# Row sums from the exponential, spread by GpSimd, and first-layer products in fours: one core of attention and token work

**Trace summary.** How to read it: one execution, slowest core, us unless ns; L and a number is a source line. 1 busy time by engine, 2 the same in 40 slices (tenths; PEclk the granted TensorE clock), 3 DMA queues, 4 the chain that set the end, 5 groups by cost and what they waited for, 6 DMA issues and landing times. The chain is left out here.

```text
span 2741.8 us, 93584 instructions
## 1 busy us (share of the span) xinstructions
PE 2408.7 (88%) x37584; PEld 1488.3 (54%) x37584; DVE 1770.1 (65%) x5444; ACT 1655.9 (60%) x3262; POOL 456.0 (17%) x458
## 2 busy tenths in 40 slices
PE   4889899898739999999976879999999999999955
PEld 3666666666513333333322227777777777777731
DVE  3666666666556888888842237777777776777722
ACT  3777777777536666666641226666666666666610
POOL 4122221111001121212221001111111111111100
PEclk8999999999959999999995789999999999999976
DMA  5322232222210111111118872334343333333369
GB/s 110 98 79 80 76 89 71 64 70 72 64 46 33 39 61 55 62 58 43 46 54 180 232 181 79 103 97 107 97 107 97 104 99 98 102 98 107 90 200 338
DMA packets 349358, 266.40 MB, mean 97 GB/s; under 512 B 102898, under 2 KB 312435, under 8 KB 347315
## 3 DMA queue, kind: packets, MB, share of 16 engines
q1 hardware_dynamic: 337362, 235.46, 30.8%
q0 software_dynamic: 2880, 16.78, 2.6%
q10 hardware_dynamic: 8704, 8.39, 0.9%
HBM read 147.50 MB, written 113.11 MB: 95 GB/s over the span
## 5 line engine op out<-in xcount | busy, mean ns | idle before, releaser
L1523 DVE COPY wf<-ps_w 128x512 f32<-128x512 f32 x1024 | 659.0, 686 | 272.0 <-PE ps_w L1417 266.8
L1488 ACT COPY wf<-ps_w 128x512 f32<-128x512 f32 x1024 | 572.3, 592 | 333.5 <-PE ps_w L1414 333.4
L1434 PE MATMUL ps_y<-wf,u_w 128*32 128x128 f32 x16384 | 554.1, 276 | 0.2 <-issue 0.2
L697 PE MATMUL ps_f<-h_sb,w2t 128*128 128x512 f32 x1024 | 513.1, 621 | 20.1 <-ACT h_sb L763 20.1
L1434 PEld LDWEIGHTS ps_y<-wf,u_w 128*32 128x32 f32 x16384 | 417.8, 110 | 54.2 <-issue 1.2
L763 ACT ACTIVATE h_sb<-ps_h 128x512 f32<-128x512 f32 x512 | 278.7, 594 | 157.4 <-PE ps_h L690 157.4
L1414 PE MATMUL ps_w<-v_w,mst 54*128 54x128 bf16 x4096 | 331.2, 219 | 6.9 <-ACT wf L1488 1.3
L1417 PE MATMUL ps_w<-v_w,mst 51*128 51x128 bf16 x4096 | 331.2, 219 | 0.0
L407 ACT ACTIVATE a_prob<-a_neg,a_nmax 128x308 f32<-128x308 f32 x512 | 285.5, 558 | 63.6 <-DVE a_nmax L460 63.5
L1414 PEld LDWEIGHTS ps_w<-v_w,mst 54*128 54x128 bf16 x4096 | 230.5, 95 | 142.2 <-ACT wf L1488 96.0
L401 ACT COPY a_prob_t<-a_ps_t 128x384 f32<-128x384 f32 x512 | 241.4, 472 | 94.6 <-PE a_ps_t L325 94.6
(11 more groups left out here) (206 smaller groups left out, 3010.9 us busy)
## 6 DMA issues: line engine op xcount, KB each, us to landing
prod_d<-y_sb SPq DMA_DIRECT2D x128, 256.0 KB, 2.2
sig_d<-spec SPq DMA_DIRECT2D x16, 1024.0 KB, 11.1
a_sig<-sig_d SPq DMA_DIRECT2D x64, 256.0 KB, 3.4
y_t<-prod_d SPq DMA_DIRECT2D x256, 64.0 KB, 2.8
inv_d<-g_sb SPq DMA_DIRECT2D x128, 128.0 KB, 2.8
g_in<-inv_d SPq DMA_DIRECT2D x16, 1024.0 KB, 7.4
a_v_win<-v_d SPq DMA_DIRECT2D x256, 55.0 KB
a_x_tok<-in_x POOLq DMA_DIRECT2D x32, 256.0 KB, 4.0
```

The lines of the kernel that those rows point to most:

```text
L697: pe.matmul(ps_o[h][:, :], w2t[:, c, :], h_sb[u % 4][:, :], start=(c == 0), stop=(c == CHUNKS - 1)).then_inc(h_used, 1)
L1434: mm = pe.matmul(ps_y[q][32 * j:32 * j + 32, (s % 4) * 128:(s % 4 + 1) * 128], by, wf[u % 2][:, col:col + 2, :], start=(c == 0), stop=(c = ...
L1488: nc.scalar.copy(wf[u % 2][:, 0:128, EG * g:EG * g + EG], bank(n, 0)[:, :].rearrange("p (e c) -> p c e", e=EG)).then_inc(p_copied, 1)
L1523: dve.tensor_copy(wf[u % 2][:, 128:256, EG * g:EG * g + EG], bank(n, 1)[:, :].rearrange("p (e c) -> p c e", e=EG)).then_inc(q_copied, 1)
```

**Old kernel.**

| what | us |
|---|---|
| median of 3 timed runs | 2751.78 (2749.27 to 2754.53) |
| the profiled execution | 2743.54 |
| its span, first to last instruction | 2741.8 |
| PE busy | 2408.7 (88%) |
| DVE busy | 1770.1 (65%) |
| ACT busy | 1655.9 (60%) |
| POOL busy | 456.0 (17%) |
| mean granted TensorE clock | 0.938 of 2.4 GHz |

**Reference program.**

```
# x: (4, 64, 64, 128); gn, ln: group norm and layer norm without weights
x = x + attention(gn(x))      # 7x7 windows, 4 heads of 32 channels, relative bias,
                              # softmax over the 49 keys, projection
t = x.reshape(4, 4096, 128)
z = ln(t)                     # token phase
cp = cumprod(cos(z.reshape(4, 4096, 16, 8) + theta), axis=-1)
x1 = layernorm(z + concat([cp[..., -1:], cp[..., 1:]]), gamma1, beta1)
q = cos(phi) * cos(x1[..., :8])
ffn = relu(q @ w1.T + b1) @ w2.T + b2            # 2048 hidden units
t = t + layernorm(x1 + ffn, gamma2, beta2)
t = t + spectral(ln(t))       # causal convolution with 16 filters, a hard Gumbel choice
```

**Modification.** In attention the exponential writes each head's row sum as a second output (accum_out). DVE inverts the 128 x 4 sums, GpSimd spreads them to 128 x 128 (`widen`), PE turns them as one more transpose beside head 3's, and DVE copies head 3 and the turned sums together (`put_last`, in place of ACT's fourth `put`). `mix` is then one product. The products with ones are gone. Items are one a tile from tile 0 on, two chunks ahead instead of four; x has eight buffers instead of four; PRE runs in another order, with the transposes ahead of the weights' arrival, and DVE normalises the first two chunks.

In the token phase `hidden` makes four units at once on rows 0, 32, 64 and 96; h_sb has eight buffers; the next step's first four come before this step's last second-layer products; half 0 of the output is turned in its own step after unit 18; z2 has two buffers; ACT's additions stand up to one unit later; q is packed four times. Ahead of step 0 the first group's statistics and normalise come before the packing of the weights.

```
-    PRE = [("x", X) for X in range(ROWS)] + [("g", 0)] + [(w, X) for X in range(2) for w in "qkv"]
+    PRE = [("x", X) for X in range(ROWS)] + [("g", 0), ("k", 0), ("q", 0), ("k", 1), ("v", 0), ("v", 1), ("q", 1)]
     def items(T):
+        if tc < 3:
+            return [("vqk"[tc], G + 2)] if G + 2 < CHUNKS else []
+        if G < 3:
+            return [("x", ROWS + 2 * G), ("x", ROWS + 2 * G + 1)]
...
+            def widen(T):
+                pool.wait_ge(inverted, T + 1)
...
+                pool.tensor_copy(rs_w[T % 2][:, :].rearrange("p (h d) -> p h d", h=HEADS),
+                                 rs[:, :].rearrange("p (h a) -> p h a", a=1).to_broadcast([128, HEADS, HD])).then_inc(widened, 1)
...
+            for T in range(TILES + 1):
+                if T >= 1:
+                    widen(T - 1)
...
+                if T < TILES:
+                    if T % ACROSS == 1 and T // ACROSS + 3 < CHUNKS:
+                        normalise(T // ACROSS + 3)
...
             def turn(T, h):
...
+                if h == 3:
+                    pe.wait_ge(widened, T + 1)
+                    mm = pe.transpose(ps_t[h % 2][:, PARTS * 128:], rs_w[T % 2][:, :], ident[:, :])
...
-                for c in range(PARTS):
-                    n = min(KP, KEYS - c * KP)
-                    for g in range(HEADS):
-                        mm = pe.matmul(ps_o[g * HD:(g + 1) * HD, 128:256], ones[0:n, :],
...
-                nc.scalar.activation(prob[T % 2][h][:, 0:KEYS], neg[h][:, :], ACT.Exp, bias=nmax[:, h:h + 1], scale=-1.0).then_inc(expd, 1)
+                nc.scalar.activation(prob[T % 2][h][:, 0:KEYS], neg[h][:, :], ACT.Exp, bias=nmax[:, h:h + 1], scale=-1.0,
+                                     accum_out=sums[T % 2][:, h:h + 1]).then_inc(expd, 1)
...
             def mix(T):
-                dve.reciprocal(rs[:, :], ps_o[:, 128:256]).then_inc(inverted, 1)
...
+                dve.tensor_tensor(o_t[:, :], ps_o[:, 0:128], head_t(T % 2, HEADS, 0), ALU.mult).then_inc(mixed, 1)
+            def invert(T):
+                dve.wait_ge(expd, HEADS * T + HEADS)
...
+                dve.reciprocal(rs[:, :], sums[T % 2][:, :]).then_inc(inverted, 1)
+            def put_last(T):
+                dve.wait_ge(p_turned, HEADS * T + HEADS)
...
+                dve.tensor_copy(prob_t[T % 2][:, (HEADS - 1) * PARTS * 128:], ps_t[(HEADS - 1) % 2][:, :]).then_inc(last_put, 1)
...
                 if T < TILES:
+                    shift(T, 0)
+                if 0 <= T - 1 < TILES:
+                    invert(T - 1)
...
+            def hidden(p, g, j, warm):
...
+                for k in range(WAYS):
+                    u = WAYS * j + k
+                    if warm or j:
+                        pe.wait_ge(*rectified(g, u - WAYS))
+                    at = slice(TILE * k, TILE * k + ROWS)
+                    pe.matmul(ps_h[k][:, :], w1t[at, u % CHUNKS, :], q_t[p][at, (u // CHUNKS) * 512:(u // CHUNKS + 1) * 512], start=True, stop=True).then_inc(h_ready, 1)
...
             def step(p, g, ahead=True, behind=True, warm=True):
+                for j in range(UNITS // WAYS):
+                    if j + 1 < UNITS // WAYS:
+                        hidden(p, g, j + 1, warm)
+                    elif ahead:
+                        hidden(1 - p, g + 1, 0, True)
+                    for u in range(WAYS * j, WAYS * j + WAYS):
+                        second(g, u, warm)
+                        if behind and u == 2:
+                            turn_o(g - 1, 1, True)
+                        if u == 18:
+                            turn_o(g, 0, warm)
+                        if ahead and u == 25:
+                            turn_q(g + 1, True)
...
-                    if behind and u == 27:
+                    if behind and u == 28:
                         root(3, g - 1)
-                    if ahead and u == 30:
+                    if ahead and u == 31:
                         q_out(1 - p, g + 1)
```

More of the change, by code:

```diff
@@ L248, in _ @@
                     pool.memset(prob[p][h][:, KEYS:], 0.0).then_inc(cleared, 1)
-            for X in range(4, 12):
+            for X in range(ROWS, 2 * ROWS):
                 more_x(X)
[L251 to L263, removed]
+            normalise(2)
+            pool.wait_ge(set_up, 8)
+            for T in range(TILES + 1):
+                if T >= 1:
+                    widen(T - 1)
+                    t = T - 1
+                    pool.wait_ge(res_loaded[t % 3], 16 * (t // 3) + 16)
+                    pool.tensor_tensor(res[t % 3][:, :], res[t % 3][:, :], bp[:, :], ALU.add).then_inc(res_done, 1)
+                if T < TILES:
+                    if T % ACROSS == 1 and T // ACROSS + 3 < CHUNKS:
+                        normalise(T // ACROSS + 3)
+                    for w, X in items(T):
+                        if w == "x":
+                            more_x(X + 8)
         @block.tensor
@@ L447, in item @@
                     dve.wait_ge(gn_sd, X + 1)
-                    dve.reciprocal(gr[X % 2][:, :], gv[:, 2:3]).then_inc(gn_done, 1)
+                    dve.reciprocal(gr[X % 2][:, :], gv[:, 2:3]).then_inc(gn_stats, 1)
+                    if X == 0:
+                        dve.wait_ge(gn_stats, 3)
+                        for Y in range(2):
+                            xs = xt[0][:, cols(Y)]
+                            dve.tensor_scalar(xs, xs, gm[0][:, :], gr[0][:, :], ALU.subtract, ALU.mult).then_inc(set_up, 1)
                 elif w in "qk":
@@ L493, in _ @@
                     mix(T - 3)
-                for h in range(HEADS):
-                    if T < TILES:
-                        shift(T, h)
-                    if h == 1 and T >= 3:
-                        total(T - 3)
-                if T < TILES:
+                if T < TILES:
+                    shift(T, 0)
+                if 0 <= T - 1 < TILES:
+                    invert(T - 1)
+                if T < TILES:
+                    shift(T, 1)
+                    shift(T, 2)
+                if T >= 3:
+                    total(T - 3)
+                if T < TILES:
+                    shift(T, 3)
                     for _ in items(T):
@@ L727, in _ @@
             step(1, STEPS - 1, ahead=False)
-            for h in range(2):
-                turn_o(STEPS - 1, h, True)
+            turn_o(STEPS - 1, 1, True)
         @block.scalar
@@ L736, in _ @@
                 nc.scalar.copy(w2t[:, c, :], ps_h[c % 4][:, 0:128]).then_inc(w_copied, 1)
-            for n in range(2):
-                act.wait_ge(w_turned, CHUNKS + n + 1)
-                nc.scalar.copy(w1t[:, 8 * n:8 * n + 8, :], ps_q[0:SPAN, :].rearrange("p (c f) -> p c f", f=128)).then_inc(w_copied, 1)
-            act.wait_ge(phi_sin, 1)
-            nc.scalar.activation(phi_in[:, 1, :], phi_in[:, 2, :], ACT.Sin, scale=-TWO_PI).then_inc(phi_sin, 1)
             def root(n, g):
@@ L787, in step @@
                         q_cosines(g + 1)
-                    if behind and u == 27:
+                    if behind and u == 28:
                         root(3, g - 1)
-                    if ahead and u == 30:
+                    if ahead and u == 31:
                         q_out(1 - p, g + 1)
             root(0, 0)
+            act.wait_ge(phi_sin, 1)
+            nc.scalar.activation(phi_in[:, 1, :], phi_in[:, 2, :], ACT.Sin, scale=-TWO_PI).then_inc(phi_sin, 1)
             cosines(0)
+            for n in range(2):
+                act.wait_ge(w_turned, CHUNKS + n + 1)
+                nc.scalar.copy(w1t[:, 8 * n:8 * n + 8, :], ps_q[0:SPAN, :].rearrange("p (c f) -> p c f", f=128)).then_inc(w_copied, 1)
             root(1, 0)
```

319 lines of the change are left out of this document (166 added, 153 removed).

**After the run.** Change in run time: -6.9%.

The changed kernel takes **2564.2 us** (median of 4 runs, 2558.7 to 2570.7), the kernel before 2753.2 beside it: a ratio of 0.9314, 95% interval 0.9291 to 0.9338. That is 9 us above the forecast of 2555 and inside its range. The profiled execution took 2565.9 us (span 2564.1) against 2743.5, so 177.7 us less. The total is nearly the forecast's; its parts are not, as the stages show. Columns are those of the earlier trace rows.

What follows compares the result with a forecast made beforehand. PE was taken as busy most of both large stages, in attention within a ring through DVE and ACT. 2743.5 - 21 - 11 - 124.4 - 6 - 34 = 2547, x 1.003 = 2555 us; range 2508 to 2610.

Steps and rivals of the forecast that it cites:

- the ring of attention: Attention tile: weigh, reciprocal, product, shift, exponential, next head's copy and last turn wait on each other, 5.13 us a tile.
- Rival 1: Attention: ACT bounds the tile if a sum costs 0.30 us; tile 4.75 us, total 2622 us; chance 0.15.
- rival 4: Attention: exponentials with sums need another table, 5.1 us of loads a tile; some 3120 us, slower; chance 0.02.
- PE's own work is 5.13 - 0.35 = 4.78 us: Attention tile on PE: tile length less the stand before the output projection, the base for the forecast 4.15 us.
- the start: Ahead of tile 0 and tiles 0 to 3: gains of 11 us and 21 us forecast.
- what the fours save: Token step on PE: one cost of 0.51 us serves four units, saving 4.1 us a step.
- The 62 ns: Token step: semaphore tail per four against two by the Trainium skill, 8 us over 128 fours, total 2563 us.
- 2.1 us gained, 34 over 16 steps: Token step: net gain after the step gives back 2.0 of the 4.1 us saved.
- with 0.4 at the change of step this is 3.3 us of PE waiting: Token step: PE waits 0.9 us at the wide cosine, 2.0 at the narrow, 0.4 at step change; 1.3 before.
- rival 2: Token step gains nothing: chain and fixed places take all back, or fours run pairwise; 38.5 us steps, 2589 us; chance 0.15.
- DVE's 5.26 us of standing pay for it: Token step: DVE's idle 5.26 us allows the 2.1 us gain, as the output's first half turns within its own step.
- Rival 3: Token step keeps all if DVE gets ahead of the cosines: 31 us more, 34.5 us steps, 2524 us; chance 0.12.

Runs made afterwards that it cites:

- the places moved: Changed kernel with ACT's large cosine, query cosine and first root, PE's query-tile turning and the next step's first group at other units: 2543.7 us, 0.9258.
- the last kernel: Kernel with the places moved, plus GpSimd's residual waiting for DVE's second feed-forward sum and DVE's loop written out: 2513.0 us, 0.9148.
- the kernel with the 3.9 us: Kernel with the places moved, plus GpSimd's additions kept from DVE's scalings and DVE's second normalisation ahead of the cosine products: 2610.5 us, 0.9509.

**Why the prediction was right, and where it was not.**

**Right: the ring of attention opens, and PE sets the tile, by less than 0.1 us.** The product no longer waits for a reciprocal, PE waits for none of the added semaphores in steady tiles, a sum costs 0.09 us where 0.1 was taken. Rival 1 at its price of 4.75 us a tile and rival 4 are out.

**Mis-sized: the tile, 4.00 instead of 4.15, which gave 20 us more.** The failing term is "PE's own work is 5.13 - 0.35 = 4.78 us". The two turns ahead of the projection show 0.88 in the earlier trace rows, and I counted the idle time only from their end; after the change the projection starts 0.72 after them. The last 0.16 us of a row of products is a drain in which the next can already start. Own work was 4.62, and 4.62 - 0.78 + 0.15 = 3.99. That this meets the measured tile to 0.01 is partly luck. The turned sums cost 0.20, not 0.15, and the products with ones were worth 0.66, not 0.78: weighing with them took 1.46 from start to start (430.94 to 432.40), and takes 0.80 without (430.95 to 431.75). The projection and the later turns gave 0.20 of that back, and this tile's item took 0.04 more.

**Mis-sized: the start, 25.5 instead of 32.** First scores came at 31.1 instead of 28, the fifth tile at 53.8 instead of 47. Two waits for loads that the forecast did not have show in the first four tiles. The bias of tile 0 lands late, its last part at 34.42, and DVE's first shift starts at 34.45, after 3.46 us of idle time; PE stands 3.15 us for it before the second tile's scores. And I had charged the widening on GpSimd at nothing. GpSimd was not short of time, but the widening stands behind the residual sum of the tile before, and that waits for its load:

```profile
51.49 0.46 POOL L269 TENSOR_TENSOR a_res<-a_res,a_bp 128x128 f32<-128x128 f32 x1 [6.62 <-DMA a_res<-in_x]
51.89 0.29 POOL L250 COPY a_rs_w<-a_rs 128x128 f32<-128x128 f32 x1
```
```profile
52.24 0.33 PE L348 MATMUL a_ps_t<-a_ident,a_rs_w 128*128 128x128 f32 x1 [1.79 <-POOL a_rs_w L250]
```

What made the 2.6 us ahead of tile 0 was not settled.

**Right: what the fours save.** 0.50 us each, 4.0 a step (forecast 4.1). The 62 ns that were weighed against it do not show on PE: from a four to the second layer 0.33 us (1126.28 to 1126.61), from a pair 0.32.

**Wrong: "2.1 us gained, 34 over 16 steps".** It was 9. The step that failed is "with 0.4 at the change of step this is 3.3 us of PE waiting", and the clock held unchanged beside it. PE does wait at the two cosines, as forecast, and less: 2.3 us a step. A step without a fall of the clock takes 36.7 us (970.91 to 1007.60), near the 36.4 of the working. But over ten steps the mean is 38.35, at a clock of 0.96 where before had 1.00. In a step at 0.96, 4% of the time is lost to the lower level: 1.5 us, an estimate that takes PE as busy throughout. Two steps with the same stand of 1.5 us at the query cosine, and without a turn of DVE's loop, bear it out:

```profile
970.91:1007.60 36.69, 34.58 (x114) 13.84 (x113) 30.90 (x121) 24.60 (x43) 7.97 (x3) 1.00 0.16 57
1123.50:1162.09 38.59, 36.72 (x114) 14.85 (x112) 32.77 (x130) 26.12 (x46) 7.97 (x3) 0.94 0.15 55
```

The account is then 38.5 before - 4.0 saved + 0.9 more standing (2.3, before 1.4) + 1.5 for fours that come apart (counted over the ten steps: 2.4 fours a step, 1.6 us in all) + 1.5 at 1.2 GHz = 38.4. The forecast priced these last two at nothing. With the places moved the falls became fewer, and in the last kernel, with nothing left to wait for, none is seen (1.00). The total of rival 2 (2589) did not come because attention gave 20 us more than its term; its step of 38.5 did. That the whole lies 9 us from the forecast is therefore partly luck. In the profile (2565.9 against 2547) the 20 us that the tiles gave too much stand against 25 that the token steps and 6.5 that the start gave too little, and 7.5 in the untouched spectral phase. And the 0.3% added for the timed runs, 8 us, did not come: their median is 1.6 us below the profiled execution.

**Wrong too: "DVE's 5.26 us of standing pay for it".** The room is there and does not pay, as it lies at the wrong place. Over ten steps DVE's idle time went only from 6.5 to 5.5 us a step. In the step from 970.9 on, 4.27 us of it stand ahead of the first root, which ACT takes at a fixed unit:

```profile
978.69 0.20 DVE L898 RECIPROCAL rstd<-sd 128x8 f32<-128x8 f32 x1 [4.27 <-ACT sd L808]
```

The turn of DVE's loop (1.3 us a step) and the scaling of x behind GpSimd (1.4 where it occurs) lengthen its chain, but they did so before too; new is only that GpSimd's residual meets the scaling of y, 0.6 us a step on average. Rival 3 (34.5 us a step) asked for DVE getting ahead; the last kernel shows that state, 34.2 us and 2513 us, once the places, the residual and the loop's turn were dealt with.

**Open.** In the profiles here every slow stretch within the steps lies behind a stand of PE at first-layer products, one of them behind a stand of 0.49 us (kernel with the places moved); no other beginning was seen. But not every such stand has one: 11 of the 18 of over a microsecond behind ACT's rectifications in the changed kernel do, all 14 in the kernel with the 3.9 us. Stands at the turning of the query tile never had one right behind them: none of 13 (1.4 to 1.5 us) in the kernel with the loop written out, none of the 3 of 2.1 us in the kernel with the query cosine moved. So here the falls go with the place of a stand and not with its length alone; why, and what else tells them apart, was not settled.

**What to carry to other kernels.**

When a bound engine gets faster by packing, price a wait behind it by what it breaks (products that no longer start together, a clock that falls), not by its length alone. Take an engine's own work from start to start of its rows, since the length of a row of products includes a drain that overlaps the next. A stand that can be moved but not removed points at the chain behind it: relieve that engine and give its results places with slack, both together.

**What the runs showed of the hardware.**

- ScalarE's sum of an exponential over 308 columns is a second instruction, shown with 0.19 us and costing 0.09 from start to start.
- A DVE scaling that meets a GpSimd addition waits for its end: 1.76 us instead of 0.34 at the first scaling of x, in 11 of the 16 steps of the changed kernel and in 14 of the one before; products of two SBUF tensors wait too (seven in 7.0 us instead of 2.7). Statistics do not.
- At the turn of DVE's loop, every second step, 0.95 and 1.68 us pass that nothing releases; written out, the step was 1.2 us shorter on average.
- Behind 11 of 18 stands of PE of 1.1 to 2.1 us at first-layer products the granted clock fell in the changed kernel: four passes of the second layer took 3.67 us, not 1.98. No fall came right behind a stand at the turning of the query tile, in any profile here.
